# One stage moved to image pairs with tile-by-tile stores, and a feed-forward stage with six of nine taps taken one chunk earlier

**Profiler page.** The page is one execution under the profiler, slowest core; times in us unless marked ns, Lnnn a source line. Parts: engine busy times, 40 slices in busy tenths (PEclk is TensorE's granted clock), DMA queues, the critical chain, the costliest instruction groups (busy, mean ns, idle before and its releaser), DMA issues. The chain is left out here.

```text
span 6162.8 us, 86905 instructions
## 1 busy us (share of the span) xinstructions
PE 5334.8 (87%) x34576; PEld 2451.3 (40%) x34576; DVE 4257.1 (69%) x5019; ACT 2816.7 (46%) x3991; POOL 849.9 (14%) x907
## 2 busy tenths in 40 slices
PE   6979999999979968977869799959968888888877
PEld 2435555555544423445534333323223333333323
DVE  3267677677621112268878388876979999999978
ACT  1214444444432212335521454416667867867733
POOL 0000000000000001122243000000123323323300
PEclk9989999999989989999989899979979999999999
DMA  6431221121021214344433100012310000000045
GB/s 152 121 84 22 40 40 27 34 40 28 14 74 65 70 36 149 121 134 140 134 124 119 37 27 27 32 41 89 99 51 5 28 27 13 27 27 5 15 113 149
DMA packets 302783, 397.63 MB, mean 65 GB/s; under 512 B 157164, under 2 KB 279716, under 8 KB 299132
## 3 DMA queue, kind: packets, MB, share of 16 engines
q1 hardware_dynamic: 279020, 289.46, 17.4%
q0 software_dynamic: 23376, 102.80, 4.8%
HBM read 225.68 MB, written 166.50 MB: 64 GB/s over the span
## 5 line engine op out<-in xcount | busy, mean ns | idle before, releaser
L3676 DVE TENSOR_TENSOR_SCAN s_h<-s_da,s_h 128x448 f32<-128x448 f32 x672 | 730.5, 1127 | 0.8 <-ACT s_da L3603 0.7
L3523 PE MATMUL s_py<-s_prod,s_idf 128*128 128x448 f32 x1344 | 588.7, 561 | 22.9 <-ACT s_ycol L3616 21.6
L537 PE MATMUL b_pc<-b_ca,b_wdm 128*113 128x392 f32 x1152 | 487.1, 520 | 34.7 <-DVE b_wdm L752 28.8
L3603 ACT ACTIVATE s_da<-s_dt,s_al 128x448 f32<-128x448 f32 x672 | 405.6, 657 | 199.1 <-DVE s_h L3676 148.6
L680 ACT ACTIVATE b_band<-b_psel 124x784 f32<-124x784 f32 x264 | 217.4, 823 | 427.5 <-PE b_psel L605 424.4
L537 PE MATMUL b_pc<-b_cb,b_wdm 128*113 128x392 f32 x960 | 401.8, 518 | 0.0
L3661 DVE TENSOR_TENSOR s_h<-s_dtu,s_pb 128x896 f32<-128x896 f32 x336 | 355.8, 1059 | 29.7 <-POOL s_dtu L3710 22.6
L3683 DVE TENSOR_TENSOR s_prod<-s_h,s_pc 128x896 f32<-128x896 f32 x336 | 361.6, 1076 | 0.1
L2723 DVE SCALAR_TENSOR_TENSOR j_zc<-j_zt,j_gw,j_zc 128x896 f32<-128x896 f32 x336 | 360.1, 1143 | 0.0
L3523 PEld LDWEIGHTS s_py<-s_prod,s_idf 128*128 128x128 f32 x1344 | 249.6, 193 | 218.4 <-issue 167.3
L3699 POOL TENSOR_TENSOR s_dt<-s_dt,s_dtu 128x448 f32<-128x448 f32 x168 | 249.3, 1484 | 461.3 <-DVE s_h L3676 427.9
(11 more groups left out here) (628 smaller groups left out, 11339.9 us busy)
## 6 DMA issues: line engine op xcount, KB each, us to landing
mid_qkvp<-a_out SPq DMA_DIRECT2D x84, 372.0 KB, 4.0
b_qk<-mid_qkvp SPq DMA_DIRECT2D x96, 240.2 KB
d_vt<-mid_vd SPq DMA_DIRECT2D x200, 96.0 KB
d_qs<-mid_qd SPq DMA_DIRECT2D x20, 744.0 KB, 6.0
d_ks<-mid_kd SPq DMA_DIRECT2D x20, 744.0 KB, 7.9
b_v<-mid_qkvp SPq DMA_DIRECT2D x6, 1922.0 KB
mid_pout<-d_out POOLq DMA_DIRECT2D x20, 558.0 KB, 4.6
mid_x1p<-c_out POOLq DMA_DIRECT2D x14, 744.0 KB, 4.0
```

The costliest lines, as they stand in the source:

```text
L537: mm = pe.matmul(pc[n % 2][0:113, 0:392], wdm[:, slot, p, 0:113], src, start=(w == STARTS[a]), stop=(w + 1 == STARTS[a + 1]))
L3523: mm = pe.matmul(y, idf[:, :], prod[j % 3][:, e, :], start=(pr == 0 and e == 0), stop=False)
L3603: last = a.activation(da[j % 4][:, e, :], dt[s % 2][:, span(c)], ACT.Exp, scale=al[:, u, n:n + 1])
L3676: v.tensor_tensor_scan(x, along(da[j % 4][:, e, :]), x, before_, ALU.mult, ALU.add).then_inc(scanned, 1)
```

**Old kernel.**

- time, median of 3 runs: 6170.81 us (6154.97 to 6171.18)
- the profiled execution, its own time: 6164.54 us
- its span: 6162.8 us
- granted TensorE clock, mean over the span: 0.949
- busy over the span: TensorE, VectorE, ScalarE, GpSimd: 87%, 69%, 46%, 14%
- first stage: first statistics / first matmul of a tile / last matmul run: 14.13 / 61.10 / 317.46 us, 7.30 us long
- first stage: matmul group L296: x672 records, 258.7 us busy
- first stage: a chunk's three stores, L205: x84, 372.0 KB each, median 4.0 us to landing
- feed-forward: TensorE's first work to VectorE's last: 3406.53 to 4138.2 us

**Computes.**

```
mean = jnp.mean(x, axis=(0, 2, 3), keepdims=True)
var = jnp.var(x, axis=(0, 2, 3), keepdims=True)
xn = (x - mean) * jax.lax.rsqrt(var + EPS)
xn = xn * bn_gamma[None, :, None, None] + bn_beta[None, :, None, None]
qkv = _conv1x1(xn, qkv_w, qkv_b).reshape(Bx, 3, HEADS, HD, Hx, Wx)   # q is scaled by HD ** -0.5
```

```
z = jax.nn.gelu(_conv1x1(_ln_c(x1, n2g, n2b), fc1_w, fc1_b), approximate=False)
z1, z2 = jnp.split(z, 2, axis=1)
z = z1 * _dwconv3(_ln_c(z2, sgn_g, sgn_b), sg_w, sg_b)   # depthwise 3 x 3: nine taps
return x1 + _conv1x1(z, fc2_w, fc2_b)
```

**Change tried.** First stage: two images stand together as three tiles of 128 partitions (the middle one holds channels 128 to 191 of the first image and 0 to 63 of the second). There are 14 steps, each of nine output tiles of 128 partitions, made by 20 matmuls, of which eight have 64 rows and contract half of the middle tile and four have 64 columns or 64 rows and 64 columns. The half statistics of the two partition layouts are exchanged by one matmul with a swapped identity and merged on VectorE. There are eight PSUM banks and three output buffers; each tile is stored as soon as it is evicted, the first image's part from SyncE's queue and the second's from ScalarE's, 12 stores to a step. Weights, vectors and borders go through GpSimd's queue, the borders once all of the input is in. The loops over chunks are written out. Feed-forward stage: TensorE's and VectorE's order within a step changes. VectorE takes taps 0 to 5 of a chunk one step earlier (chunk s-2 in step s), spread between its other work, and begins a step with taps 6 to 8 of chunk s-3 and its gate. TensorE contracts the first tile of chunk s-4 before it expands, and its matmul order within a pair of expanded tiles changes so that both waits for free banks stand ahead of the two 64-row matmuls. No operation is added or left out there.

```diff
--- before.py
+++ after.py
-def batchnorm_qkv(nc, x, gamma, beta, qkv_wT, qkv_b, qkvp):
+def batchnorm_qkv(nc, x, gamma, beta, qkv_wT, qkv_b, ident, qkvp):
...
-        xs = sb("a_x", [G, 2, B, N])
-        wt = sb("a_wt", [G, 2, 3 * C])
-        wf = sb("a_wf", [G, 2, 3 * C])
-        qb = sb("a_qb", [G, 6])
-        stats = sb("a_stats", [G, 2, B * NCH, 6])
+        xs = sb("a_x", [128, PAIRS, 3, N])
+        wt = sb("a_wt", [128, 3, 3 * C])
+        wf = sb("a_wf", [128, 3, 3 * C])
+        swap = sb("a_swap", [128, 128])
+        qb = sb("a_qb", [128, 5])
+        stats = sb("a_stats", [128, 3, NSTAT, 6])
...
-        out = [sb(f"a_out{i}", [G, 6, 8, PW]) for i in range(2)]
-        ps = [ctx.enter_context(nc.psum_tensor(f"a_ps{i}", [G, 512], F32)) for i in range(4)]
-        psb = ctx.enter_context(nc.psum_tensor("a_psb", [G, 512], F32))
+        out = [sb(f"a_out{i}", [128, 9, 8, PW]) for i in range(OB)]
+        ps = [pt(f"a_ps{i}") for i in range(8)]
...
+        def store(eng, n, i, stored):
+
+            s, j = divmod(n, 9)
+            q, c = divmod(s, NCH)
+            b = 2 * q + i
+            rows = slice(3 + 8 * c, 11 + 8 * c)
+            half = lo if i == 0 else hi
+            pieces = {i: ((0, 0, 128, slice(0, 128)),), 2 + i: ((0, 128, 64, lo), (1, 0, 64, hi)), 4 + i: ((1, 64, 128, slice(0, 128)),),
+                      6 + i: ((2, 0, 128, slice(0, 128)),), 8: ((2, 128, 64, half),)}
+            for t, c0, channels, p in pieces.get(j, ()):
+                if n % 2:
+                    eng.wait_ge(odd_out, odds(n + 1))
+                else:
+                    eng.wait_ge(even_out, evens(n + 1))
+                eng.dma_start(qkvp[t, b * C + c0:b * C + c0 + channels, rows, :].rearrange("p h w -> p (h w)"),
+                              out[s % OB][p, j, :, :].rearrange("p h w -> p (h w)")).then_inc(stored[s % OB], 16)
 
         @block.sync
         def _(sp):
-            for b in range(B):
-                sp.dma_start(xs[:, :, b, :], xv[b]).then_inc(x_loaded[b], 16)
-            sp.dma_start(wt[:, :, :], qkv_wT.rearrange("(g p) o -> p g o", g=2)).then_inc(par_loaded, 16)
+            for q in range(PAIRS):
+                for t in range(3):
+                    sp.dma_start(xs[:, q, t, :], xv[q, :, t, :]).then_inc(x_loaded[3 * q + t], 16)
+            for n in range(9 * STEPS):
+                store(sp, n, 0, first_stored)
+            for o in range(OB):
...
+            p.memset(zero[:, :, :], 0.0).then_inc(zero_set, 1)
+            for i in range(OB):
+                p.memset(out[i][:, :, :, :], 0.0).then_inc(zero_set, 1)
+            for i in range(3 * PAIRS):
+                p.wait_ge(x_loaded[i], 16)
+            p.wait_ge(zero_set, 1)
             for t in range(3):
                 for r in (0, PW - 3):
-                    dst = qkvp[t].rearrange("(n p) h w -> p n (h w)", p=G)[:, :, r * PW:(r + 3) * PW]
-                    sp.dma_start(dst, zero[:, :, :]).then_inc(border_stored, 16)
-            with sp.Fori(0, B) as b:
-                for c in range(NCH):
-                    o = c % 2
-
-                    sp.wait_ge(evacuated_even, 3 * NCH * b + 3 * (c + 1))
-                    sp.wait_ge(evacuated_odd, 3 * NCH * b + 3 * (c + 1))
-                    for t in range(3):
-                        sp.dma_start(qv[t, b, :, :, (3 + 8 * c) * PW:(11 + 8 * c) * PW],
-                                     out[o][:, 2 * t:2 * t + 2, :, :].rearrange("p g h w -> p g (h w)")
-                                     ).then_inc(stored[o], 16)
-            sp.wait_ge(stored[0], 16 * 3 * 4 * B)
-            sp.wait_ge(stored[1], 16 * 3 * 3 * B)
-            sp.wait_ge(border_stored, 16 * 6)
-
-        @block.gpsimd
-        def _(pool):
-            pool.memset(zero[:, :, :], 0.0).then_inc(zero_set, 1)
-            pool.memset(out[0][:, :, :, :], 0.0).then_inc(zero_set, 1)
-            pool.memset(out[1][:, :, :, :], 0.0).then_inc(zero_set, 1)
+                    dst = qkvp[t].rearrange("(n p) h w -> p n (h w)", p=128)[:, :, r * PW:(r + 3) * PW]
+                    p.dma_start(dst, zero[:, :, :]).then_inc(border_stored, 16)
+            p.wait_ge(border_stored, 16 * 6)
...
+            a.wait_ge(merged, 9)
+            a.activation(std[:, :], var[:, :], ACT.Sqrt, bias=EPS).then_inc(std_done, 1)
+            a.wait_ge(bias_step, 3)
+            a.wait_ge(zero_set, 1 + OB)
+            for s in range(STEPS):
+                if s >= OB:
+                    a.wait_ge(first_stored[s % OB], 16 * 6 * (s // OB))
+                    a.wait_ge(second_stored[s % OB], 16 * 6 * (s // OB))
+                for j in range(9):
+                    n = 9 * s + j
+                    if n % 2 == 0:
+                        a.wait_ge(product, n + 1)
+                        a.activation(out[s % OB][:, j, :, 3:3 + W], ps[n % 8][:, 0:CH].rearrange("p (h w) -> p h w", w=W),
+                                     ACT.Identity, bias=bias[:, j // 2:j // 2 + 1]).then_inc(even_out, 1)
+                        if n:
+                            store(a, n - 2, 1, second_stored)
+                            store(a, n - 1, 1, second_stored)
+            store(a, 9 * STEPS - 2, 1, second_stored)
+            store(a, 9 * STEPS - 1, 1, second_stored)
...
+            for q in range(PAIRS):
+                for t in range(3):
+                    v.wait_ge(x_loaded[3 * q + t], 16)
                     for c in range(NCH):
+                        last = v.bn_stats(stats[:, t, q * NCH + c, :], xs[:, q, t, c * CH:(c + 1) * CH])
+            for t in range(3):
+                v.bn_aggr(mv[:, t, :], stats[:, t, :, :]).then_inc(merged, 1)
+            v.wait_ge(swapped, 1)
+            got = ps[0][:, 0:6].rearrange("p (t k) -> p t k", k=2)
+            v.tensor_copy(other[lo, 0:2, :], got[lo, 1:3, :]).then_inc(taken, 1)
+            v.tensor_copy(other[lo, 2, :], got[lo, 0, :]).then_inc(taken, 1)
+            v.tensor_copy(other[hi, 1:3, :], got[hi, 0:2, :]).then_inc(taken, 1)
+            v.tensor_copy(other[hi, 0, :], got[hi, 2, :]).then_inc(taken, 1)
+            v.wait_ge(taken, 4)
+            v.wait_ge(merged, 3)
+            v.tensor_tensor(half[:, :], mv[:, :, 0], other[:, :, 0], ALU.add).then_inc(merged, 1)
+            v.tensor_tensor(gap[:, :], mv[:, :, 0], other[:, :, 0], ALU.subtract).then_inc(merged, 1)
+            v.tensor_tensor(var[:, :], mv[:, :, 1], other[:, :, 1], ALU.add).then_inc(merged, 1)
+            v.wait_ge(merged, 5)
+            v.scalar_tensor_tensor(gap[:, :], gap[:, :], 0.5, gap[:, :], ALU.mult, ALU.mult).then_inc(merged, 1)
+            v.wait_ge(merged, 7)
+            v.tensor_tensor(var[:, :], var[:, :], gap[:, :], ALU.add).then_inc(merged, 1)
+            v.wait_ge(merged, 8)
+            v.tensor_scalar(var[:, :], var[:, :], 0.5, None, ALU.mult).then_inc(merged, 1)
+            v.tensor_scalar(mean[:, :], half[:, :], 0.5, None, ALU.mult).then_inc(merged, 1)
...
+            for s in range(STEPS):
+                if s >= OB:
+                    v.wait_ge(first_stored[s % OB], 16 * 6 * (s // OB))
+                    v.wait_ge(second_stored[s % OB], 16 * 6 * (s // OB))
+                for j in range(9):
+                    n = 9 * s + j
+                    if n % 2:
+                        v.wait_ge(product, n + 1)
+                        v.tensor_scalar(out[s % OB][:, j, :, 3:3 + W], ps[n % 8][:, 0:CH].rearrange("p (h w) -> p h w", w=W),
+                                        bias[:, j // 2:j // 2 + 1], None, ALU.add).then_inc(odd_out, 1)
...
-            with pe.Fori(0, B) as b:
-                for c in range(NCH):
-                    for m in range(6):
-                        n = 6 * c + m
-
-                        k = 3 * NCH * b + (n - 4) // 2 + 1
-                        if n >= 4:
-                            pe.wait_ge(evacuated_odd if m % 2 else evacuated_even, k)
-                        else:
-                            pe.wait_ge(evacuated_odd if m % 2 else evacuated_even, 3 * NCH * b)
-                        for g in range(2):
-                            last = pe.matmul(ps[n % 4][:, 0:CH], wf[:, g, m * G:(m + 1) * G],
-                                             xs[:, g, b, c * CH:(c + 1) * CH], start=(g == 0), stop=(g == 1))
-                        last.then_inc(product, 1)
+            pe.matmul(ps[0][:, 0:6], swap[:, :], mv[:, :, :].rearrange("p t k -> p (t k)"), start=True, stop=True).then_inc(swapped, 1)
...
+            for s in range(STEPS):
+                q, c = divmod(s, NCH)
+                x0, x1, x2 = (xs[:, q, t, c * CH:(c + 1) * CH] for t in range(3))
+                for j in range(4):
+                    n = 9 * s + 2 * j
+                    col = slice(128 * j, 128 * j + 128)
+                    first = free(n)
+                    pe.matmul(first[:, 0:CH], wf[:, 0, col], x0, start=True, stop=False)
+                    second = free(n + 1)
```

(160 more changed lines are left out.)

55 lines of the change are left out of this document (32 added, 23 removed).

**Predicted.** TensorE was taken to bound the first stage and VectorE the feed-forward stage; gains of 79 and 36 us sum to 115 us off 6170.8, so 6056 us, range 6010 to 6105.

**Effect.** Run time went down by 2.6%.

The kernel after took 6005.26 us (median of 4 runs, 5996.85 to 6008.05) against 6166.58 us for the kernel before in the same runs: 161.3 us less, ratio 0.9739, 95% interval 0.9721 to 0.9757. The profiled execution took 6004.98 us.

The account below looks back on a forecast made before the run.

Parts of the forecast that it names:

- the load of the input: First stage, ahead of the matmuls: no gain was counted for it; TensorE was taken as the bound once the input is in.
- The tile matmuls: First stage: 336 matmuls of about 0.75 us, 252 us, become 14 steps of 12.4 us, 173 us; 79 us less.
- pairs of 64-row matmuls that start at the same instant: First stage, TensorE: such a pair on different array halves, with its two full matmuls, takes 2.65 us; four to a step.
- the merge of the statistics: First stage, ahead of the matmuls: adds about 3 us, which the shorter last statistics give back.
- The stores: First stage: stores then need about 185 GB/s, which should fit by the share of 0.42 at 122 GB/s.
- VectorE's bound: Feed-forward stage: VectorE bounds it, with 40 us of work in a period of 44.27 us.
- the filled wait: Feed-forward step: taps taken ahead fill VectorE's 4.22 us wait for ScalarE's root, leaving 1.6 us; 31 us less in 12 steps.
- the halo wait: Feed-forward step, VectorE: a new wait for the halo, ready after some 18.7 us against 17.1 us of other work; 1.6 us.
- a few more: Feed-forward stage: a few us more gained while the pipeline fills, beside 31 us from the steps; 36 us in all.
- TensorE might take part of the gain: Feed-forward stage: TensorE, nearly as full as VectorE, may take part of the 36 us; no size given.

**Why the prediction was wrong.**

The direction was right, but the size was not: 6056 us was forecast with a range down to 6010, and the kernel took 6005.26. Of the 161 us gained, the forecast had 115. Two terms of its sum failed. It put the load of the input at nothing, as the same bytes in another layout, and the matmuls began 16.7 us earlier. And it gave the feed-forward stage 36 us, with 5 for the ends of its pipeline and the rest for a wait that the moved taps should fill; the stage gained 51.8, most of the surplus behind the last chunk, and the moved taps alone did not fill the wait.

**What made the kernel faster.** The first stage ends 105 us earlier, and with its change alone the kernel ran 105.5 us faster. 85 us of this are the stretch of tile matmuls: TensorE bounds the stage in both kernels (busy 258.77 of 264 us before, 178.65 of 179 after), and needs less time, above all because the half matmuls run two at a time. Most of the rest, 16.7 us, lies ahead of the first of these matmuls, in the load of the input. The feed-forward stage takes 51.8 us less, and with its change alone the kernel ran 55.5 us faster.

**The tile matmuls: right, a little low.** The forecast counted 336 matmuls of 0.75 us, 252 us, against 14 steps of 12.4 us, 173 us, and so 79 us. Measured were 263.7 and 178.6 us, 85 us. Beside its 252 us the old stretch had 11.7 us that the forecast left out: 5.0 us of waits between the images, which the new rotation of output buffers doesn't have, some 5 us from passes at half pace at the start and behind the first of these waits, and small change. The new one took 12.61 us a step, 3.6 us more than forecast over 14 steps because the ninth tile brings two more changes of shape, and lost 2.0 us to half pace at its start. So 79 came as near to 85 as it did because two terms that were left out, 11.7 and 5.6 us, partly cancel, which is luck.

The step had been worked out from pairs of 64-row matmuls that start at the same instant, and that is what carries the gain. With the same 20 matmuls to a step and the 64-row ones taken apart, the stretch took 252.7 us, only 10.9 us less than before; some 13 us of that are a longer start at half pace, and at full pace the order of the matmuls alone costs 61 us (16.96 us a step against 12.61). Tiles of 128 partitions cut the matmuls from 336 to 280, but each change between a full and a 64-row matmul costs 0.2 us (0.95 us a matmul where every neighbour differs, 0.75 where none does), and eats most of it: 14 steps of 16.96 us are 237 us, against 252 for 336 matmuls. In pairs the half matmuls cost one matmul's time for two and halve the changes: 3 x 0.75 + 2 x 0.2 = 2.65 us, which is what the trace shows (2.66). That matmuls on different row groups run at once is also what the Trainium skill says (TensorE: Matmul & The Clock Gate, Part 3: Packing small matmuls), and the trace agrees, with both starting at 128.34 us.

**The load of the input: missed.** The forecast let the start of the matmuls stay where it was, at 61 us, the merge of the statistics weighed against shorter last statistics. It came at 44.4 us. The forecast had no term for the 9.6 MB of input, the same bytes in another layout; they came at 366 GB/s instead of 219. Transfers over 128 partitions made the difference, as far as the runs show. With each of these cut into 96 and 32 partitions the load ran at 235 GB/s and the matmuls began at 63.4 us; the kernel before, with transfers of 96 partitions and one group of channels each, stayed at 236 GB/s. What the forecast did weigh came out: with the transfers cut, the last part of the input landed 2.1 us later than in the kernel before (48.87 and 46.80 us), and the first tile's matmul followed 14.6 us behind it, in the kernel before 14.3. The transfer engines were busy all the time in the slow loads (share 1.00 to 1.02), so a share near 1 didn't mean that they moved what they can. The Trainium skill (SBUF — State Buffer, Door 1: The DMA port swizzle) says that a transfer's bandwidth depends on how many of 16 ports its partitions reach, and its table gives partitions 64 and up to the odd ports. By that table of the Trainium skill 96 partitions still reach all 16 ports, but load them unevenly. The direction agrees. Worked out from that section of the Trainium skill, with two thirds of 96 rows on the eight even ports at 218 GB/s together, an estimate would be 327 GB/s; measured were 219 to 236, well below it, and why stays open.

**The stores: right.** The forecast held that 12 smaller stores to a step fit beside the matmuls. The queues have nothing to do with the gain: with all stores issued by SyncE the stage ended at the same 227.5 us. Only the end got shorter, by 3.3 us, most likely because the last tile is stored by itself.

**The feed-forward stage: VectorE's bound was right, the filled wait and the drain were not.** The forecast was 36 us, measured were 51.8. It saw VectorE as the bound with one wait in each step, that of 4.22 us in the step it read, and expected 31 us from the steps. Over the twelve steps between the second and the last chunk's centring the time went from 541.0 to 508.7 us, 32.3 us less. This agreement is luck and hides two errors. The step read was the fastest of those with full work: it took 44.27 us, where the mean of the twelve was 45.1. Three of them in a row took 47.85 us, and in those the granted clock was 0.93. Busy time by stretch, a full-clock step and a slow one of before (the last columns are the granted clock, the DMA share and GB/s):

```profile
3671.00:3715.00 44.00, 41.99 (x124) 17.04 (x124) 39.13 (x37) 23.48 (x27) 0.00 (x0) 1.00 0.10 32
3851.00:3899.00 48.00, 45.99 (x126) 18.08 (x124) 39.94 (x38) 23.49 (x27) 0.00 (x0) 0.93 0.09 29
```

In the slow step TensorE waited 1.67 us for a GELU and then ran at half clock, 1.2 GHz, for some 7 us (granted 0.57 from 3877 to 3885 us), with some 0.83 us to a pass of a full matmul and not 0.43; VectorE's wait behind it grew to 7.80 us:

```profile
3877.25 1.76 PE L2545 MATMUL j_p<-j_xn,j_w 64*128 64x448 f32 x2 [1.67 <-ACT j_zt L2632]
3878.94 1.86 PE L2546 MATMUL j_p<-j_xn,j_w 128*128 128x448 f32 x2
```

```profile
3892.70 1.56 DVE L2729 TENSOR_TENSOR j_xn<-j_ce,j_rs 128x1344 f32<-128x1344 f32 x1 [7.80 <-ACT j_rs L2617]
```

Once the taps had moved, the clock was 1.00 over 382 us of that stretch, with TensorE's new order and with its old one, where it had been 0.97 with both orders as before (the changed kernel and the one before):

```profile
3478.00:3860.00 382.00, 370.59 (x1119) 147.26 (x1118) 360.25 (x334) 212.47 (x243) 0.00 (x0) 1.00 0.10 33
```

```profile
3580.00:3995.00 415.00, 396.91 (x1120) 158.38 (x1120) 358.45 (x334) 211.32 (x243) 0.00 (x0) 0.97 0.09 30
```

A step of the changed kernel then takes 42.37 us. So against the step that was read the gain is only 1.9 us, less than the 2.6 forecast, because beside the halo wait (0.33 us, forecast 1.6) waits of 0.95 and 0.73 us for the means had come in; the three slowest steps, at 5.5 us each, made up for it. How many such steps there are differs from run to run: with the same old feed-forward stage behind a first stage that loads each group of channels by itself, eight steps took some 47.8 us and the stage 752.1 us instead of 743.3.

Why the clock fell is open. TensorE's wait of 1.67 us is not enough to explain it, as in four steps at a granted clock of 1.00, that which was read among them, the same wait took 1.29 to 2.05 us. With the taps moved, its longest wait there was 1.0 us with its old order and 0.7 with its new one, and no such slow step was left; whether that is the reason was not tried.

The filled wait itself was a step of the forecast that failed for the taps alone. With VectorE's new order and TensorE's old one a step took 43.93 us, 0.3 us less than the step that was read: 1.90 us of waiting for the halo and 2.1 to 2.5 us for TensorE's first contracted tile stood in place of the 4.22. It took TensorE's new order to bring the step to 42.37 us.

The rest is the ends of the stage, where the forecast had "a few more" for the time in which the pipeline fills and put 5 us. The gain is at the other end. From the last chunk's centring to VectorE's last instruction it took 104.8 us before and 82.2 after. Before, 21 taps (3.2 us each) were still to be taken at that point, in the changed kernel 16; the five taps are 16 us of the 22.6, and shorter waits the rest. The five taps went into the start, where VectorE had waited 23.81 us in one go for the third chunk's root; up to the second chunk's centring the stage took 3.5 us longer than before.

**TensorE's order there** was not priced in the forecast, which said only that TensorE might take part of the gain. With VectorE's new order and TensorE's old one the stage took 697.8 us, so TensorE's order is worth 6.3 us of the 51.8. It takes 12.2 us out of the twelve steps (520.9 to 508.7 us) and gives about half of it back at the two ends of the stage. Of the 45.5 us of VectorE's order, 24 lie behind the last chunk's centring and 20 in the steps, most of these in the slow ones that are gone.

**What to carry to other kernels.**

When a layout changes, price its transfers anew, above all whether they cover all 128 partitions: a load with its engines' share at 1.0 can still run at two thirds of what another shape gets. Half-height matmuls pay most where they stand in pairs on different halves of the array; count the changes of shape in TensorE's order, not only the matmuls. In a software pipeline look at several steps, not at one, ask whether another engine's order holds the wait in place that is to be filled, and count what is left behind the last chunk: work moved a step ahead is also work taken off the drain.

**What was not expected of the hardware.**

A matmul of 448 fp32 columns took 0.75 us from start to start after one of the same shape and 0.95 us where each neighbour had another number of rows, at the same granted clock of 1.00. With the change of shape the weight load began together with its matmul (130.03 and 130.04 us); between two full matmuls it began 0.38 us ahead. Loads with transfers of 96 partitions, in one kernel with 32 beside them, ran at 219 to 236 GB/s and those with 128 at 366 GB/s, with the transfer engines' share at 1.00 to 1.02 and at 0.91. And TensorE ran its first tile matmuls at half pace for some 4 us in the changed kernel and for 32 us in the one run with the half matmuls taken apart, with the granted clock given as 1.00.
